# A decoder layer on eight cores: score waves on four bank pairs, one-bank keys, queries and values, and a ternary difference formed by adding transfers

## The edit

A unit of scores may sit on any aligned pair of the eight banks, where before it used three pairs. Keys and queries of batches 1 to 3, and the values of every batch, take one bank where they took two, and their copies are joined. VectorE's copies of queries 1 to 3 move to ScalarE. PV, YT and norm work on two groups at a time, with a separate bank for YT. Weight chunks grow from 1,024 to 2,048 columns (three in place of six) with single tiles in place of rings of two. The subtraction wC of VectorE is gone: ScalarE writes the negated weights (wN), one adding transfer (wM) adds them to the selected scales, and a second (wD) adds the sum to the weights. The context is loaded ahead of the waves, token blocks 2 and 3 behind the first shift transfers. The pick of the owned rows and the rounding of the context leave GpSimd. The squares of the hidden part are summed in part by VectorE, ahead of TensorE.

```diff
-WCH = 1024
+WCH = 2048
 NW = WALL // WCH
 WBANK = 512
...
 PE_ORDER = """
-keT:0@6 ckv:0@7 q:0:0@0 keT:1@7 k:0:0@2 k:0:1 q:0:1 SS:0:1@4,2 q:1:0@0 q:1:1 ckv:1@6 SS:2:3@4,2 ckv:2@7 veff@6 wS:0:0@7
-k:1:0@0 M:0@6 SS:4:5@4,2 k:1:1 wS:0:1@7 ckv:3@6 V:0@4 M:1@7 W:6:0@0,2 wS:1:0@6 q:2:0@4 W:7:1@2,0 q:2:1 wS:1:1@7 W:8:2@0,2
-q:3:0@4 q:3:1 wS:2:0@6 W:9:3@2,0 k:2:0@4 wS:2:1@7 k:2:1 W:10:4@0,2 M:2@6 PV:0@7 W:11:5@4,0 YT:0 PV:1@6 W:12:6@2,0 YT:1 M:3@7
-wS:3:0@6 wS:3:1@7 W:13:7@4,0 wS:4:0@6 V:1@2 wS:4:1@7 W:14:8@4,0 PV:2@6 PV:3@7 W:15:9@2,0 k:3:0@4 YT:2 k:3:1 YT:3 W:16:10@0,2
-M:4@6 PV:4@7 wS:5:0@6 W:17:11@4,0 PV:5@6 YT:4 W:18:12@2,0 M:5@7 V:2@4 YT:5 wS:5:1@7 W:19:13@0,2 PV:6@6 W:20:14@4,2 YT:6
-PV:7@7 W:21:15@0,2 ctxmax@6 YT:7 V:3@4 W:22:16@2,0 PV:8@7 M:6@6 W:23:17@4,0 PV:9@6 YT:8 YT:9 M:7@7 TT:18:19@2,4 PV:10@7
-PV:11@6 YT:10 TT:20:21@0,2 YT:11 xoT@7 PV:12@6 TT:22:23@4,0 PV:13@7 YT:12 YT:13 PV:14@6 PV:15@7 YT:14 YT:15
+keT:0@0 ckv:0@1 q:0:0@4 k:0:0@2 q:0:1 keT:1@1 ckv:1@7 k:0:1 SS:0:1@0,6 SS:2:3@2,4 k:1:0@1 k:1:1 q:1:0@0 SS:4:5@2,6 M:0@4
+q:1:1 veff@2 M:1@1 wS:0:0@7 wS:0:1@0 wS:0:2@5 wS:0:3@1 V:0@4 W:6:0@2,6 W:7:1@4,0 W:8:2@2,6 ckv:2@5 W:9:3@2,0 W:10:4@4,6
+W:11:5@0,2 k:2:0@7 V:1@6 k:2:1 PV:0@2 PV:1@3 wS:1:0@4 q:2:0@0 wS:1:1@1 M:2@7 q:2:1 wS:1:2@5 YT:0@3 wS:1:3@2 q:3:0@7 YT:1@4
+q:3:1 M:3@2 ckv:3@5 W:12:6@0,2 W:13:7@6,4 W:14:8@2,0 W:15:9@4,6 wS:2:0@3 k:3:0@2 k:3:1 W:16:10@4,0 M:4@6 PV:2@7 W:17:11@4,2
+V:2@6 YT:2@1 M:5@7 W:18:12@2,4 W:19:13@6,0 wS:2:1@3 PV:3@5 wS:2:2@2 ctxmax@1 wS:2:3@7 YT:3@4 W:20:14@0,2 W:21:15@4,6
+W:22:16@2,0 W:23:17@4,6 M:6@3 PV:4@2 M:7@3 V:3@1 PV:5@6 YT:4@0 TT:18:19@2,4 TT:20:21@6,0 YT:5@5 TT:22:23@2,6 PV:6@0 YT:6@0
+xoT@2 PV:7@1 YT:7@6
...
 DVE_ORDER = """
-q:0 k:0:1 max:0 max:1 q:1 max:2 max:3 max:4 max:5 wB:0 wT:0 max:6 wO:0 q:2 max:7 wU:0 wC:0 wB:1 max:8 wT:1 wO:1 q:3 max:9
-wU:1 wB:2 max:10 wT:2 wO:2 wU:2 max:11 norm:0 wC:1 norm:1 max:12 wC:2 max:13 wB:3 wO:3 wT:3 max:14 wU:3 wB:4 max:15 norm:2
-norm:3 wT:4 max:16 wO:4 sta:0 max:17 norm:4 cmax:0 max:18 norm:5 cmax:1 wU:4 cmax:2 cmax:3 max:19 cspread max:20 norm:6 wC:3
-max:21 norm:7 ctxmax wB:5 wC:4 max:22 max:23 norm:8 own sta:1 norm:9 far:0 cq1 wT:5 nrm:0 norm:10 wO:5 norm:11 wU:5 wC:5
-far:1 sta:2 norm:12 norm:13 cq2 gs:13 norm:14 norm:15 gs:15 sta:3 far:2 nrm:1 nrm:2 nrm:3
+q:0 k:0:1 max:0 max:1 max:2 max:3 max:4 max:5 cmax:0 cmax:1 max:6 cmax:2 max:7 max:8 wB:0 max:9 wO:0 wT:0 wU:0 max:10 max:11
+cmax:3 norm:0 cspread norm:1 wB:1 wT:1 max:12 max:13 max:14 max:15 wO:1 max:16 sta:0 max:17 norm:2 far:0 max:18 own nrm:0
+max:19 ctxmax norm:3 wU:1 max:20 max:21 max:22 max:23 wB:2 sta:1 wO:2 norm:4 wT:2 wU:2 cq norm:5 far:1 sta:2 norm:6 nrm:1
+gs:6 norm:7 gs:7 sta:3 far:2 nrm:2 nrm:3
 """.split()
 
 POOL_ORDER = """
-wD:0 wD:1 wD:2 res:0 rs:0 own wD:3 res:1 wD:4 cq res:2 wD:5 rs:1 xoT rs:2 rs:3
+wM:0 wD:0 res:0 rs:0 xoT wM:1 wD:1 res:1 wM:2 wD:2 rs:1 res:2 rs:2 rs:3
 """.split()
...
-        elif kind == "V":
-            use((kind, *n), banks[0], 2)
         elif kind in ("k", "q"):
             if n[1] == 0:
-                use((kind, n[0]), banks[0], 2)
+                use((kind, n[0]), banks[0], 1 if n[0] else 2)
         elif banks:
...
-HIDDEN_DVE = (("h", 0), ("h", 1), ("rest", 0), ("h", 2), ("rest", 1), ("lo", 1))
+HIDDEN_DVE = (("h", 0), ("h", 1), ("rest", 0), ("h", 2), ("rest", 1), ("sum", 0), ("sum", 1), ("lo", 1))
 HIDDEN_POOL = (("sq", 0), ("sq", 1), ("lo", 0))
-HIDDEN_PE = (("hi", 0), ("sq", 0), ("hi", 1), ("mid", 0), ("whole", 2), ("sq", 1), ("sq", 2), ("mid", 1), ("lo", 1), ("lo", 0))
-LATE_WEIGHTS = 2
+
+HIDDEN_PE = (("hi", 0), ("hi", 1), ("mid", 0), ("whole", 2), ("mid", 1), ("sum", 0), ("sum", 1), ("sq", 2), ("lo", 1), ("lo", 0))
+LATE_WEIGHTS = 1
...
-            sp.dma_start(xT[:, :, tok(2)], xT_in[2]).then_inc(ld["xT2"], 16)
             sp.dma_start(w_third[:], w_third_in).then_inc(ld["w_third"], 16)
-            sp.wait_ge(ld["w_third"], 16)
-            sp.dma_start(xT[:, :, tok(3)], xT_in[3]).then_inc(ld["xT3"], 16)
+            for n in range(B):
+                sp.dma_start(ctx_sb[:, n], ctx_in[n].rearrange("(k p) n -> p k n", p=P)).then_inc(ld["ctx"], 16)
...
                 if u == 1:
+                    sp.wait_ge(shift_second[0], 64)
+                    for n in (2, 3):
+                        sp.dma_start(xT[:, :, tok(n)], xT_in[n]).then_inc(ld[f"xT{n}"], 16)
                     for n in range(B):
-                        if n:
-                            sp.wait_ge(ld["x"], 16 * n)
                         sp.dma_start(x_sb[:, 2 * n:2 * n + 2], x[n].rearrange("(q p) c -> p q c", p=P)).then_inc(ld["x"], 16)
-                if u == 3:
-                    for n in range(B):
-                        if n:
-                            sp.wait_ge(ld["ctx"], 16 * n)
-                        sp.dma_start(ctx_sb[:, n], ctx_in[n].rearrange("(k p) n -> p k n", p=P)).then_inc(ld["ctx"], 16)
                     sp.dma_start(bias_sb[:], bias.to_broadcast([P, C])).then_inc(ld["bias"], 16)
             sp.wait_ge(y3_done, 1)
...
-                if kind == "wD":
-                    pool.wait_ge(wdelta_done, n + 1)
-                    nc.gpsimd.dma_start(w_sb[:, n], w_delta[:, n % 2], accum_op=ALU.add).then_inc(wtern_done[n], 16)
-                elif kind == "cq":
-                    pool.wait_ge(c_scaled_done, 2)
-                    pool.wait_ge(c_magic_done, 2)
-                    pool.wait_ge(veff_in, 1)
-                    nc.gpsimd.tensor_tensor(c_shifted, c_magic, c_scaled[:, 0], ALU.add).then_inc(c_shift_done, 1)
-                    pool.wait_ge(c_shift_done, 1)
-                    nc.gpsimd.tensor_tensor(c_minus_q[:], c_magic, c_shifted, ALU.subtract).then_inc(c_minus_q_done, 1)
+                if kind == "wM":
+                    pool.wait_ge(wsel_done, n + 1)
+                    pool.wait_ge(wminus_done, n + 1)
+                    nc.gpsimd.dma_start(w_on[:], w_minus[:], accum_op=ALU.add).then_inc(wdelta_done[n], 16)
+                elif kind == "wD":
+                    pool.wait_ge(wdelta_done[n], 16)
+                    nc.gpsimd.dma_start(w_sb[:, n], w_on[:], accum_op=ALU.add).then_inc(wtern_done[n], 16)
                 elif kind == "res":
...
-                elif kind == "wC":
-                    dve.wait_ge(wsel_done, n + 1)
-                    if n >= 2:
-                        dve.wait_ge(wtern_done[n - 2], 16)
-                    nc.vector.tensor_tensor(w_delta[:, n % 2], w_on[:, n % 2], w_sb[:, n], ALU.subtract).then_inc(wdelta_done, 1)
...
+                elif kind == "wN":
+                    act.wait_ge(ld[f"w{n}"], 16)
+                    if n:
+                        act.wait_ge(wdelta_done[n - 1], 16)
+                    nc.scalar.activation(w_minus[:], w_sb[:, n], ACT.Copy, scale=-1.0).then_inc(wminus_done, 1)
...
+                elif step == "sum":
+                    dve.wait_ge(hsq_done[n], 1)
+                    nc.vector.tensor_reduce(h_sq_sum[:, n], units(h_sq, n).rearrange("p (j t) -> p t j", t=P), AX_X, ALU.add).then_inc(hsum_done, 1)
...
-                    nc.tensor.matmul(bank(k + m)[:, 0:T], keT[half(m)], ckvT[half(m), n], start=True, stop=True).then_inc(k_full[m], 1)
+                    dst = bank(k)[:, m * T:(m + 1) * T] if n else bank(k + m)[:, 0:T]
+                    nc.tensor.matmul(dst, keT[:, m], ckvT[:, n], start=True, stop=True, skip_group_check=True).then_inc(k_full, 1)
```

More of the change, by code:

```diff
@@ L66 @@
 """.split()
 ACT_ORDER = """
[L69 to L72, removed]
@@ L160, in layer @@
         x_sb = sb("x_sb", [P, NT, C])
-        keT = sb("keT", [P, P])
-        veff = sb("veff", [P, C])
-        ckvT = sb("ckvT", [P, B, T])
+        keT = sb("keT", [NL, 2, P])
+        veff = sb("veff", [NL, C])
+        ckvT = sb("ckvT", [NL, B, T])
         ctx_sb = sb("ctx_sb", [P, B, CC, C])
@@ L208, in layer @@
         probs0 = sb("probs0", [P, T0_RING, 2, 2, 2, P])
[L209 to L211 removed]
+        yT_sb = sb("yT_sb", [P, 2, 2 * T])
+        rden = sb("rden", [P, 2, 2 * QB * 4])
+        y_sb = sb("y_sb", [P, B, GROUPS, QB, C // GROUPS])
         stats = sb("stats", [P, NT + 2, 6])
@@ L239, in layer @@
         qctx = sb("qctx", [P, CC, C], BF16)
[L241 to L245, removed]
+        w_abs2 = sb("w_abs2", [P, WCH], BF16)
+        w_scale = sb("w_scale", [P, WCH], BF16)
+        w_signed = sb("w_signed", [P, WCH], BF16)
+        w_on = sb("w_on", [P, WCH], BF16)
+        w_minus = sb("w_minus", [P, WCH], BF16)
         table_first = sb("table_first", [P, 1])
-        w_whole = w_abs2[:].rearrange("p a n -> p (a n)").bitcast(F32)[:, 0:2 * C].rearrange("p (j d) -> p j d", j=2)
+        w_whole = w_abs2[:].bitcast(F32)[:, 0:2 * C].rearrange("p (j d) -> p j d", j=2)
         c_scaled = sb("c_scaled", [P, 2, CC * C])
-        c_magic = wqT[:].rearrange("p m c n -> p (m c n)")
-        c_shifted = w_third[:, 0:CC * C]
+        c_shifted, c_magic = c_scaled[:, 0], c_scaled[:, 1]
         c_minus_q = sb("c_minus_q", [P, CC * C], BF16)
@@ L268, in layer @@
```

(167 more changed lines are left out.)

127 lines of the change are left out of this document (58 added, 69 removed).

## The computation

```python
# x: 4 batches x 256 tokens x 256; 16 heads of 16
y  = causal_softmax_attention(x @ Wq.T, keys and values from c_kv = x @ Wdkv.T)   # latent size 64
x1 = layernorm(x + y)
xa = fp8_dequant(x1) @ fp8_dequant(ctx) + bias      # fp8 scale: 448 / max |.| over the WHOLE tensor
x2 = layernorm(x1 + xa)
h  = silu(x2 @ tern(Wgate)) * (x2 @ tern(Wup))      # hidden size 1024
out = layernorm(x2 + rms_norm(h) @ tern(Wproj))
# tern(w): bf16; per group of 64: scale = mean |w|; q = clip(round(w / scale), -1, 1); w + (q * scale - w)
```

## The kernel as it stood

| What | Value |
|---|---|
| Median of 3 runs | 128.67 us (127.82 to 134.31) |
| Profiled execution, its time | 128.52 us |
| Its span, slowest core (core 7) | 126.7 us, granted TensorE clock 0.966 |
| Spans of all cores | 123.4 to 126.7 us |
| Busy: TensorE matmul / VectorE / ScalarE / GpSimd | 107.6 / 92.9 / 68.9 / 31.2 us |
| Chain that ended last: PE / DVE / issue / ACT / DMA | 58 / 24 / 6 / 4 / 4 % |

### One profiled run, no edit

One profiled execution on the slowest core, in us unless ns is written; L12 is line 12 of the kernel. 1 busy time (PEld: TensorE's weight loads), 2 busy tenths in 40 slices (PEclk: granted clock), 3 DMA queues, 4 the chain that ended last, 5 costly groups with the idle time before them and its releaser, 6 DMA issues.

```text
span 126.7 us, 3303 instructions; the slowest of 8 cores (123.4 to 126.7 us)
## 1 busy us (share of the span) xinstructions
PE 107.6 (85%) x1309; PEld 63.7 (50%) x1309; DVE 92.9 (73%) x197; ACT 68.9 (54%) x128; POOL 31.2 (25%) x51
## 2 busy tenths in 40 slices
PE   5999999999999768999999899989785856579950
PEld 1366664455755433465554456545442413269940
DVE  5763853978988917497798967989999997544541
ACT  4026257786788819478775645875956641015500
POOL 5300110001110420200539103510859020104611
PEclk9999999999999985699999999999999999999997
DMA  3741665018559581734200003150004000000001
GB/s 44 197 129 52 158 151 83 4 19 156 106 142 171 81 151 30 166 99 105 91 4 0 6 0 65 23 92 1 0 5 85 3 3 0 0 5 0 0 0 41
DMA packets 6383, 7.81 MB, mean 62 GB/s; under 512 B 640, under 2 KB 4704, under 8 KB 6368
## 3 DMA queue, kind: packets, MB, share of 16 engines
q0 software_dynamic: 1760, 3.15, 16.4%
q1 hardware_dynamic: 4176, 4.06, 11.1%
q10 hardware_dynamic: 432, 0.39, 1.3%
HBM read 7.41 MB, written 0.13 MB: 60 GB/s over the span
## 4 chain that ended last, share of the span: by engine, by line
PE 58%; DVE 24%; issue 6%; ACT 4%; DMA 4%; POOL 1%; POOLq 0%; SPq 0%; ACTq 0%; DVEq 0%
PE psum L955 11%; PE psum L938 6%; PE psum L959 6%; PE psum L1024 5%; PE psum L1119 4%; PE psum L909 4%; DMA kq<-negT 4%; PE psum L1008 3%; PE psum L1079 3%; PE psum L1017 3%; PE psum L1065 2%; DVE neg_max L731 2%; DVE neg_max L728 2%; PE psum L1031 2%; ACT probs L598 2%
## 5 line engine op out<-in xcount | busy, mean ns | idle before, releaser
L598 ACT ACTIVATE probs<-psum 128x1024 f32<-128x1024 f32 x24 | 24.6, 1024 | 18.3 <-PE psum L970 13.1
L728 DVE TENSOR_REDUCE neg_max<-psum 128x4 f32<-128x1024 f32 x16 | 19.3, 1219 | 8.7 <-PE psum L955 8.7
L970 PE MATMUL psum<-kq 32*128 32x256 f32 x128 | 17.2, 424 | 0.0
L955 PE MATMUL psum<-kq 32*128 32x256 f32 x128 | 17.2, 424 | 0.0
L1065 PE MATMUL psum<-probs,v_aug 128*32 128x256 f32 (+1 forms) x256 | 13.2, 331 | 2.7 <-DVE y_sb L741 2.7
L938 PE MATMUL psum<-mask_b,ident_b 64*64 64x256 bf16 (+2 forms) x96 | 9.9, 282 | 4.0 <-DMA kq<-negT 1.9
L731 DVE TENSOR_REDUCE neg_max<-psum 128x8 f32<-128x1024 f32 x8 | 9.7, 1222 | 4.4 <-PE psum L959 4.3
L909 PE MATMUL psum<-group_b 128*128 128x512 bf16 x37 | 10.6, 441 | 1.6 <-DVE group_b L698 1.5
L955 PEld LDWEIGHTS psum<-kq 32*128 32x128 f32 x128 | 10.2, 194 | 3.4 <-issue 2.9
L471 POOL DMA_DIRECT2D w_sb<-in_w_ffn x6 | 3.2, 538 | 34.3 <-DMA w_sb<-in_w_ffn 14.8
L1065 PEld LDWEIGHTS psum<-probs,v_aug 128*32 128x32 f32 x256 | 6.8, 109 | 8.9 <-DVE y_sb L741 3.3
(11 more groups left out here) (148 smaller groups left out, 214.9 us busy)
## 6 DMA issues: line engine op xcount, KB each, us to landing
w_sb<-in_w_ffn POOLq DMA_DIRECT2D x6, 256.0 KB, 4.0
w_sb<-w_delta POOLq DMA_DIRECT2D x6, 256.0 KB, 3.6
xT<-in_xT SPq DMA_DIRECT2D x4, 256.0 KB, 4.2
x_sb<-in_x SPq DMA_DIRECT2D x4, 256.0 KB, 3.7
ctx_sb<-in_ctx SPq DMA_DIRECT2D x4, 256.0 KB, 2.9
w_third<-in_w_third SPq DMA_DIRECT2D x1, 320.0 KB, 3.3
wqT<-in_w_query SPq DMA_DIRECT2D x2, 128.0 KB, 4.6
kq<-negT SPq DMA_DIRECT2D x16, 2.0 KB
```

The source lines that it names most:

```text
L598: nc.scalar.activation(dst, src, ACT.Exp, scale=SCALE).then_inc(exp_done, 1)
L728: nc.vector.tensor_reduce(to, src.rearrange("p (j v t) -> p j v t", j=2, v=2), AX_X, ALU.max, negate=True).then_inc(max_done, 1)
L955: ins = nc.tensor.matmul(bank(k + j)[:, T * v:T * (v + 1)], q_sb[rows, v, b, m, P:T], k_sb[rows, v, b, m], start=False, stop=True, skip_gr ...
L970: ins = nc.tensor.matmul(bank(k + j)[:, T * v:T * (v + 1)], k_sb[rows, v, b, m, 0:P], q_sb[rows, v, b, m], start=False, stop=True, skip_gr ...
```

## Forecast, written ahead of the run

TensorE was taken to bound the waves of scores up to about 90 us, VectorE to set the pace from 90 to 100 us. The sum: 128.7 - 1.9 - 1.4 - 2.0 - 0.7 + 0.7 = 123.4 us, range 118.5 to 128.5.

## On the chip

New time over old: 1.045, so slower.

| | Before | After |
|---|---|---|
| Median (runs) | 128.9 us (4) | 134.03 us (4; 133.15 to 134.94) |
| Slowest core of the profiled execution | 126.7 us (core 7) | 133.1 us (core 5) |
| Spans of all cores | 123.4 to 126.7 us | 124.9 to 133.1 us |
| VectorE busy / ScalarE busy | 92.9 / 68.9 us | 84.4 / 73.4 us |

The ratio is 1.045, with a 95% interval of 1.0337 to 1.0563: slower. VectorE lost 8.5 us of work, as the change meant, and the end came later all the same.

What follows compares the result with a forecast made beforehand.

Steps and rivals of the forecast that it cites:

- the allowance of 0.7 us: Time given back: three chunks each need two adding transfers in turn, and the first batch is tighter; 0.7 us added.
- The rival: Last chunk's transfer pair delays GpSimd, batch 2's residual and statistics: 7 us late, about 131.5 us; chance of slower 0.08.
- The size of a transfer pair: In the slower case: two transfers of twice the size at 3.6 us a half, up to 14 us.
- the half that was assumed: In the slower case: VectorE has other work for about half of the pair's up to 14 us, leaving 7 us late.
- half of a dip of the kernel before: TensorE's slow clock of 0.77 between 40 and 52 us, worth 2.8 us; about half regained, 1.4 us.
- the small shift transfer: TensorE's idle time between 40 and 52 us that ends with the transfer of the shifts; all 1.9 us gone.
- The reason given: For the 1.9 us: more TensorE work between each M and its wave, and weight loading removed from that moment.
- The 2.0 us expected from VectorE near the end: From 90 to 100 us VectorE sets the pace; of 8.0 us removed, only what pulls the last norms forward counts, 2 us.
- The last part: Half of 16 one-column products go, near 1.0 of 1.9 us; VectorE's two new sums return perhaps 0.3 us; 0.7 us saved.

Runs made afterwards that it cites:

- both edits: Against the kernel after: two tiles for the selected scales, and rstd of batch 1 and the residual of batch 2 between the last two adding transfers; 123.06 us.

## Afterwards

### Why the prediction was wrong

**The direction.** 123.4 us was forecast, with a range of 118.5 to 128.5 us and a chance of 0.08 for slower; 134.03 us was measured, 4.5% slower. The step that failed is the allowance of 0.7 us for what the second adding transfer and a tighter first batch give back; no row stood behind it. What was given back is 9.6 to 11.0 us. With two tiles for the selected scales, and with the square root of batch 1 and the residual of batch 2 moved between the last two transfers, the kernel took 123.06 us, 11.0 us less; with VectorE's subtraction back in place of the first transfer it took 124.42 us, 9.6 us less.

**The main cause.** The ternary difference became two transfers of 512 KB in series, each landing 4.5 to 8.1 us after its issue, on a single tile and in the order of an engine that others wait for. It stalls the kernel twice. Near 50 us VectorE's compare of chunk 1 waits for the landing of chunk 0's second transfer, 14.6 us after the first was issued; the row maxima stand behind the compare, and TensorE idles 5.0 us. A second tile alone took the time from 134.03 to 126.55 us. Near 100 us the last chunk's first transfer lands 6.6 us after its issue, and batch 2's residual stands behind it in GpSimd's order; VectorE idles 6.7 and TensorE 6.3 us. Moving that residual and the square root ahead of the second transfer, and nothing else, gave 129.76 us. The two gains, 7.5 and 4.3 us, come near to the 11.0 us of both, so they are two places on one path.

**The rival was half named.** The prediction's strongest slower case was the second stall alone: VectorE 7 us late, and 131.5 us as the time. (Its terms, 128.7 + 7 - 5.3 + 1.5, give 131.9.) The 7 us were right, as VectorE idled 6.7 us, but not what they are worth: with this stall alone in it the kernel took 126.55 us, 3.5 us above the one with neither, and still below the 128.67 us of before. The stall that made the change slower was the first one, which was not seen at all: with it alone the kernel took 129.76 us. The diff shows it: the compare waited for a step of its own engine before and for a transfer's semaphore now, with one tile in place of two. That a number of the rival lies near the measured time is therefore partly luck.

**The size of a transfer pair.** It was taken as 3.6 us for each 256 KB, up to 14 us for the pair. The first pair took 14.6 us and the last one's first transfer 6.6 us, so the size was right. VectorE stood waiting for the landing for only 3.5 of the first pair's 14.6 us, less than the half that was assumed. What was missing is where these 3.5 us stand: ahead of the row maxima in VectorE's order, so that they become idle time of TensorE.

**The clock.** The forecast counted half of a dip of the kernel before as regained, and none as newly lost. After each of the two stalls the granted clock fell to half, 1.2 in place of 2.4 GHz: in the slices behind 50 us, and again from 100 to 110 us, at a mean of 0.52. The page "TensorE: Matmul & The Clock Gate" of the Trainium skill describes, in Part 1, a clock that drops when the array goes idle and needs work to return; the trace agrees, with full clock up to each hole and half of it behind. The fill of 11 products took 4.87 us there. A third dip is not the stalls': the 96 products of the feed-forward part took 7.15 us on the slowest core, where they took 5.52 us in the kernel before, but the clock had been back at 1.00 from 113 to 116 us before it fell to 0.67 between 119 and 122 us. Two of eight cores show it in this profile, four of eight in that of the kernel with VectorE's subtraction back, which has neither stall, and none in the kernel before. What in the changed last part brings it on was not tried.

**What was right.** The rest of the change is a gain, and near the forecast sum: 123.06 us without the two stalls. The terms behind that sum came out differently. TensorE had waited 1.9 us for the small shift transfer between 40 and 52 us; with both edits it is busy 11.98 of 12 us there at full clock, against 9.42 us at 0.77 before. The reason given, that weight loading leaves this moment, does not hold: the last load of 512 KB is issued at 37.08 us, such loads land 9.0 us after their issue, and the DMA engines are busier there than before (0.69 against 0.57). Nor is the wait gone for good, as TensorE waits 1.1 us for a shift transfer at 84 us and 1.7 us for the later load of a token block at 32 us. The last exponential starts at 90.7 us in place of 95.9 us, 5.2 us earlier, where the forecast had 3.3 us (1.9 of waiting and 1.4 of clock); how the 5.2 us split was not tried. The 2.0 us expected from VectorE near the end do not show behind that point: from the last exponential to the spreading of the maximum it is 8.6 us with both edits (90.7 to 99.3) and 9.0 us before (95.9 to 104.9). The last part gave 0.5 us where 0.7 us was forecast, by spans of 21.3 and 21.8 us from that product to the end.

**The traded work.** Without the stalls, the two adding transfers are worth little against the subtraction: 123.06 against 124.42 us. These two kernels differ in the tile and in GpSimd's order too, and the profiled run of the second has those 96 products at 7.13 us on its slowest core, against 5.52 us, so the 1.4 us are not a measure of the transfers.

### What to carry to other kernels

When a step moves from a compute engine to a transfer, list every later step, on any engine, whose semaphore now comes from its landing, and every step that stands behind the issuing engine's wait; then give the tile a ring as deep as issue to landing, here 14.6 us for a pair, asks for. Here 8.5 us of busy time taken from VectorE bought less than the landings put into its order cost, first as idle time of all who follow and then in the clock. Before undoing a change that came out slower, look for such a wait: here one tile and one exchange of steps turned 4.5% slower into 4.3% faster.

### What the runs showed of the hardware

The masking of the weights' sign bits on VectorE takes 0.69 us for 128 x 2,048 elements, but 2.57 us once in the kernel after, on the slowest core. The timeline there (start us, us, engine, line) shows GpSimd's descriptor writing and its residual running at the same time:

```profile
47.16 2.57 DVE L793 TENSOR_SCALAR w_signed<-w_sb 128x2048 uint16<-128x2048 uint16 x1
```

```profile
47.00 0.87 POOL L485 DMA_DIRECT2D w_sb<-w_on  x1 [7.50 <-DMA w_on<-w_minus]
47.57 1.60 POOL L489 TENSOR_TENSOR y_sb<-y_sb,x_sb 128x512 f32<-128x512 f32 x1
```

The other cores and kernels tell the two apart. The step stands 120 times in the profiles of the five kernels with chunks of 2,048 columns. In 56 of them a residual runs beside it, and it takes 1.76 to 2.59 us; in the other 64 it takes 0.68 or 0.69 us. In 13 of these 64 GpSimd's descriptor writing overlaps it, in six of them for most of it, as on core 4 of the kernel with the residual moved:

```profile
48.12 0.69 DVE L793 TENSOR_SCALAR w_signed<-w_sb 128x2048 uint16<-128x2048 uint16 x1
```

```profile
48.02 0.92 POOL L485 DMA_DIRECT2D w_sb<-w_on  x1 [7.83 <-DMA w_on<-w_minus]
```

With VectorE's subtraction back, where the residual alone runs beside the step, it takes 1.76 us on all eight cores. So it is the residual that holds the step, and not the descriptor writing. The page "SBUF — State Buffer" of the Trainium skill, in "Who interferes with whom", says that a tensor_scalar of VectorE in a two-port mode and GpSimd share one pair of ports, and that whoever issues first blocks the other outright. The trace agrees that they exclude each other: in the slow case VectorE's step ends 0.56 us after the residual, close to its own undisturbed length. It does not show who issued first, as by the recorded starts VectorE's step did (47.16 against 47.57 us). In the kernel with both edits this step is on the chain that ended last, for 1.95 us at 48.69 us. An exchange of the two steps might gain some 1.3 us there, an estimate from 1.95 and 0.69 us that was not tried.

A weight load of 512 KB landed in 9.0 us where one of 256 KB took 4.0 us, while an adding transfer of 512 KB between tiles took 5.6 or 6.6 us where 256 KB took 3.6 us.
